# Pre-norm graph attention: the normalised rows turned by VectorE blocks and DMA instead of TensorE

## The edit

The three transposes of a sample on TensorE are gone. VectorE turns the normalised rows by 32x32 blocks into `h_blocks`, two samples side by side; four transfers write them to DRAM and one brings them back as `hT_in` for both samples. ScalarE makes `hT_hi` and GpSimd makes `hT_lo`, each for two samples in one instruction, out of SBUF. The input ring of x has four slots instead of eight, and x is loaded a second time into `x_res`, where GpSimd adds the output bias in place, for the residual. The PSUM bank of the transposes goes to a second context bank. The q/k tiles are spread as 1, 2, 1, 2, and the order of work within a step changes on SyncE, GpSimd, ScalarE and VectorE. The head (first loads, splitting of the weights) is ordered anew.

```diff
+LEAD_N = 11
+LEAD_B = 10
+LEAD_S = 8
+LEAD_X = 14
+LAG_F = 1
+LAG_S = 3
...
+    X_RING = 4
+    SHARE = [[0], [1, 2], [3], [4, 5]]
+    TILE = [(0, 0), (1, 0), (0, 1), (1, 1), (1, 2), (0, 2)]
...
+    SPLIT_HI_AT = (START + 4, START + 4, START + 5, START + 6)
+    SPLIT_LO_AT = (START + 5, START + 5, START + 6, START + 7)
...
+        x_in = sb("x_in", [P, X_RING, H])
+        x_res = sb("x_res", [P, X_RING, H])
+        h_blocks = sb("h_blocks", [P, Q, C, 2, W])
+        hT_in = sb("hT_in", [P, Q, C, 2, W])
+        h_turned = nc.dram_tensor("h_turned", (Q, W, Q, C * 2 * W), F32, kind="Internal").ap()
...
-        ps_ctx = psum("ps_ctx", [P, 512])
-        ps_hT = psum("ps_hT", [P, 512])
+        ps_ctx = [psum(f"ps_ctx{i}", [P, 512]) for i in range(2)]
...
 # SyncE
+            def load_x_again(it, s):
+                if inside(it, s):
+                    here = at(it, s)
+                    wait(sp, out_ready, count(it, s, plus=1 - X_RING))
+                    sp.dma_start(x_res[:, s % X_RING, :], x[bass.ds(here, 1), :, :].rearrange("b p n -> (b p) n")).then_inc(x_res_loaded[s % X_RING], 16)
...
+            def turn_h_out(it, s):
+                read, made = [held(sp, v) for v in (pairs(it, s, 16), count(it, s, plus=1))]
+                wait(sp, hT_loaded, read)
+                wait(sp, h_blocks_ready, made)
+                for i in range(Q):
+                    sp.dma_start(h_turned[:, :, i, :].rearrange("j a n -> a j n"),
+                                 h_blocks[i * W:(i + 1) * W, :, :, :, :].rearrange("a j c u b -> a j (c u b)")).then_inc(h_turned_out, 16)
+            def turn_h_in(it, s):
+                split, out_there = [held(sp, v) for v in (pairs(it, s), pairs(it, s, 16 * Q, 16 * Q))]
+                wait(sp, hT_split, split)
+                wait(sp, h_turned_out, out_there)
+                sp.dma_start(hT_in[:].rearrange("p i c u b -> p (i c u b)"),
+                             h_turned.rearrange("j a i n -> (j a) (i n)")).then_inc(hT_loaded, 16)
...
+            def step(it, s):
+                if s % 2:
+                    turn_h_out(it, s + LEAD_B)
+                store(it, s - LAG_S)
+                load_x(it, s + LEAD_X)
+                load_x_again(it, s)
+                load_adj(it, s + LEAD_ADJ)
...
+                if s % 2:
+                    turn_h_in(it, s + LEAD_B)
+                turn(it, s)
...
 # GpSimd
+            def hT_to_lo(it, s):
+                wait(pool, hT_hi_ready, pairs(it, s, plus=1))
+                pool.tensor_tensor(hT_pair(hT_lo, s), hT_landed(), hT_pair(hT_hi, s).bitcast(F32),
+                                   ALU.subtract).then_inc(hT_split, 1)
...
             def step(it, s):
+                add_bf(it, s - LAG_F)
+                make_mask(it, s + 2)
                 normalise(it, s)
-                make_mask(it, s + 2)
-                add_bf(it, s + LEAD_X)
                 norm_factors(it, s + LEAD_M)
+                if s % 2 == 0:
+                    hT_to_lo(it, s + LEAD_S)
...
 # ScalarE
             def hT_to_hi(it, s):
+                wait(act, v_ready, count(it, s, plus=2 - RING))
+                wait(act, hT_loaded, pairs(it, s, 16, 16))
+                act.activation(hT_pair(hT_hi, s), hT_landed(), ACT.Copy).then_inc(hT_hi_ready, 1)
...
             def step(it, s):
                 exps(it, s)
                 ctx_to_hi(it, s - LAG_C)
+                drain_qk(it, s, slice(0, 1 - s % 2))
                 layer_norm(it, s + LEAD_N)
-                drain_qk(it, s)
-                hT_to_hi(it, s + LEAD_H)
+                if s % 2 == 0:
+                    hT_to_hi(it, s + LEAD_S)
+                drain_qk(it, s, slice(1 - s % 2, 2))
...
 # TensorE
-                wait(pe, cT_split, count(it, s))
+                wait(pe, cT_split, count(it, s, plus=-1))
...
-                for c in range(C):
-                    last = pe.transpose(hT_bank(it, s)[:, c * P:(c + 1) * P], h_rows[:, s % 2, c * P:(c + 1) * P], ident[:])
-                last.then_inc(hT_ready, 1)
...
-                        wait(pe, hT_split, count(it, g * GROUP, plus=GROUP))
+                        wait(pe, hT_split, pairs(it, g * GROUP, plus=GROUP // 2))
...
 # VectorE
+            def turn_h_blocks(it, s):
+                wait(dve, h_turned_out, pairs(it, s, 16 * Q))
+                wait(dve, h_ready, count(it, s, plus=1))
+                dve.transpose(h_blocks[:, :, :, s % 2, :].rearrange("p j c b -> p c j b"),
+                              h_rows[:, s % 2, :].rearrange("p (c j b) -> p c j b", c=C, j=Q)).then_inc(h_blocks_ready, 1)
...
             def step(it, s):
+                turn_h_blocks(it, s + LEAD_B)
+                row_moments(it, s + LEAD_M)
                 drain_v(it, s + LEAD_V)
                 invert_sums(it, s)
                 split_context(it, s - LAG_C)
-                qk_to_lo(it, s)
-                turn_blocks(it, s)
-                hT_to_lo(it, s + LEAD_H)
-                residual(it, s - LAG_C)
-                mask_and_max(it, s + 1)
-                row_moments(it, s + LEAD_M)
+                if s % 2:
+                    turn_blocks(it, s)
+                    qk_to_lo(it, s, slice(0, 1))
+                    mask_and_max(it, s + 1)
+                    residual(it, s - LAG_C)
+                else:
+                    qk_to_lo(it, s, slice(0, 1))
+                    turn_blocks(it, s)
+                    qk_to_lo(it, s, slice(1, 2))
+                    residual(it, s - LAG_C)
+                    mask_and_max(it, s + 1)
```

More of the change, by code:

```diff
@@ L70, in bass_preln_graph_attention @@
     LOOPS = (B - LEAD_M - FIRST) // RING
-    SPLIT_AT = (START + 5, START + 6, START + 7, START + 10)
+    LOOPS_SP = (B - LEAD_X - FIRST) // RING
+    SPLIT_HI_AT = (START + 4, START + 4, START + 5, START + 6)
+    SPLIT_LO_AT = (START + 5, START + 5, START + 6, START + 7)
     ZERO_AT = START + 7
-    AFTER, END = FIRST + RING * LOOPS, B + LAG_C
+    END = B + LAG_C
     with ExitStack() as ctx:
@@ L142, in bass_preln_graph_attention @@
         b_loaded = sem("b_loaded")
-        x_loaded = [sem(f"x_loaded{i}") for i in range(RING)]
+        x_loaded = [sem(f"x_loaded{i}") for i in range(X_RING)]
+        x_res_loaded = [sem(f"x_res_loaded{i}") for i in range(X_RING)]
         adj_loaded = [sem(f"adj_loaded{i}") for i in range(2)]
@@ L155, in bass_preln_graph_attention @@
         h_ready = sem("h_ready")
-        hT_ready = sem("hT_ready")
+        h_blocks_ready = sem("h_blocks_ready")
+        h_turned_out = sem("h_turned_out")
+        hT_loaded = sem("hT_loaded")
         hT_hi_ready = sem("hT_hi_ready")
@@ L196, in lap, with pairs @@
             return it * (RING // ring) + (s // ring + 1)
+        def pairs(it, s, per=1, plus=0):
+            return it * (RING // 2 * per) + (s // 2 * per + plus)
         def wait(eng, semaphore, value):
@@ L209, in inside, with run, hT_pair, hT_landed @@
             return not isinstance(it, int) or 0 <= s < B
-        def run(eng, step):
+        def run(eng, step, loops=LOOPS):
             for s in range(START, FIRST):
                 step(0, s)
-            with eng.Fori(0, LOOPS) as it:
+            with eng.Fori(0, loops) as it:
                 for s in range(FIRST, FIRST + RING):
                     step(it, s)
-            for s in range(AFTER, END):
+            for s in range(FIRST + RING * loops, END):
                 step(0, s)
+        def hT_pair(parts, s):
+            return parts[:, :, s % RING:s % RING + 2, :].rearrange("p c u (i b) -> p c u i b", i=Q)
+        def hT_landed():
+            return hT_in[:].rearrange("p i c u b -> p c u i b")
         def group_tiles(it, s):
@@ L226, in group_tiles @@
             return [(t, it * (2 * TILES) + (g * TILES + t)) for t in SHARE[(s + 1) % GROUP]]
-        def hT_bank(it, s):
-            return ps_ctx if isinstance(it, int) and s < RING and s % 2 else ps_hT
         def tile_bank(t):
@@ L283, in load_x @@
                     here = at(it, s)
-                    wait(sp, x_bf_ready, count(it, s, plus=1 - RING))
-                    wait(sp, h_ready, count(it, s, plus=1 - RING))
-                    sp.dma_start(x_in[:, s % RING, :], x[bass.ds(here, 1), :, :].rearrange("b p n -> (b p) n")).then_inc(x_loaded[s % RING], 16)
+                    wait(sp, h_ready, count(it, s, plus=1 - X_RING))
+                    sp.dma_start(x_in[:, s % X_RING, :], x[bass.ds(here, 1), :, :].rearrange("b p n -> (b p) n")).then_inc(x_loaded[s % X_RING], 16)
+            def load_x_again(it, s):
[3 more added lines that the diff above has]
+                    sp.dma_start(x_res[:, s % X_RING, :], x[bass.ds(here, 1), :, :].rearrange("b p n -> (b p) n")).then_inc(x_res_loaded[s % X_RING], 16)
             def load_adj(it, s):
@@ L301, in store @@
             def store(it, s):
+                if not inside(it, s):
+                    return
                 here = at(it, s)
@@ L311, in turn @@
                 r = s % 2
```

(134 more changed lines are left out.)

28 lines of the change are left out of this document (10 added, 18 removed).

## The program it belongs to

```python
h = jnp.maximum(_layernorm(x, axis=-1), 0.0)
q = _heads(h @ Wq + bq); k = _heads(h @ Wk + bk); v = _heads(h @ Wv + bv)
scores = jnp.einsum('bhqd,bhkd->bhqk', q, k) / np.sqrt(HEAD_SIZE)
bias = jnp.where(adj, 0.0, -9000000000000000.0)[:, None]
probs = jax.nn.softmax(scores + bias, axis=-1)
ctx = jnp.einsum('bhqk,bhkd->bhqd', probs, v)
ctx = ctx.transpose(0, 2, 1, 3).reshape(B, S, H)
return x + (ctx @ Wf + bf)
```

## The kernel as it stood

| what | value |
|---|---|
| time, median of 3 runs | 1180.68 us (1179.8 to 1181.12) |
| the profiled execution: its time, its span | 1179.75 us, 1178.0 us |
| TensorE matmul busy | 1138.3 us (97%) |
| VectorE busy | 893.6 us (76%) |
| ScalarE busy | 693.9 us (59%) |
| GpSimd busy | 546.8 us (46%) |
| share of the chain of waits on the transposes (`ps_hT`) | 3.2% of the span |
| block transpose of the probabilities, 128x768 (VectorE) | 979 ns |
| `hT_lo`, 128x384 (VectorE), two of them in the timeline | 0.52 and 0.56 us |
| add of the output bias, 128x384 (GpSimd) | 1016 ns |
| one load of `pT`: issued, and `context` of that step starts | 600.78 us, 606.64 us |
| DMA, 400 to 800 us | share 0.48, 135 GB/s |
| DMA, 0 to 10 us | share 0.78, 235 GB/s |
| granted TensorE clock, 400 to 800 us | 1.00 |

### Its profile

One profiled execution on the slowest core, in us unless ns is written; L12 is line 12 of the kernel. 1 busy time (PEld: TensorE's weight loads), 2 busy tenths in 40 slices (PEclk: granted clock), 3 DMA queues, 4 the chain that ended last, 5 costly groups with the idle time before them and its releaser, 6 DMA issues.

```text
span 1178.0 us, 27323 instructions
## 1 busy us (share of the span) xinstructions
PE 1138.3 (97%) x7104; PEld 984.2 (84%) x7104; DVE 893.6 (76%) x2982; ACT 693.9 (59%) x2216; POOL 546.8 (46%) x1287
## 2 busy tenths in 40 slices
PE   5899999999999999999999999999999999999985
PEld 4788888888888888888888888888888888888874
DVE  7687877787877787877787877787877787877663
ACT  7656566556566556566556566556566556566442
POOL 4445444545444545444545444545444545444431
PEclk9999999999999999999999999999999999999998
DMA  5145444445444545444545444445444455444454
GB/s 165 52 134 151 126 132 127 145 136 149 127 129 127 145 136 149 127 129 127 145 136 149 127 129 128 144 136 149 127 129 127 144 136 149 128 128 114 120 134 114
DMA packets 136346, 156.21 MB, mean 133 GB/s; under 512 B 15744, under 2 KB 119936, under 8 KB 136320
## 3 DMA queue, kind: packets, MB, share of 16 engines
q1 hardware_dynamic: 136320, 155.91, 47.8%
HBM read 80.35 MB, written 75.50 MB: 132 GB/s over the span
## 4 chain that ended last, share of the span: by engine, by line
PE 92%; ACT 3%; DVE 2%; DMA 1%; issue 1%; POOL 0%; SPq 0%; DVEq 0%; POOLq 0%; ACTq 0%
PE ps_qk L497 35%; PE ps_out L497 18%; PE ps_v L497 16%; PE ps_sc L514 11%; PE ps_ctx L526 8%; PE ps_hT L538 3%; ACT shared L441 2%; DMA x_in<-in_x_dram 1%; DVE cT_lo L632 0%; DVE k_parts L663 0%; POOL shared L408 0%; DMA shared<-turned 0%; ACT cT_hi L469 0%; DVE hT_lo L654 0%; DVE shared L647 0%
## 5 line engine op out<-in xcount | busy, mean ns | idle before, releaser
L441 ACT ACTIVATE shared<-shared,neg_max 128x128 f32<-128x128 f32 x768 | 297.9, 389 | 358.1 <-DVE neg_max L623 358.1
L378 POOL TENSOR_TENSOR rstd<-var_eps,minus_half 128x1 f32<-128x1 f32 x128 | 75.5, 590 | 503.9 <-DVE var_eps L613 503.9
L408 POOL TENSOR_SCALAR shared<-shared,inv_sum 128x128 f32<-128x128 f32 x768 | 271.4, 375 | 62.4 <-DVE inv_sum L640 59.1
L497 PE MATMUL ps_qk<-hT_hi,w_hi 128*128 128x512 f32 x576 | 243.9, 423 | 7.7 <-DVE hT_lo L654 6.1
L497 PE MATMUL ps_qk<-hT_lo,w_hi 128*128 128x512 f32 x576 | 228.0, 396 | 0.0
L497 PE MATMUL ps_qk<-hT_hi,w_lo 128*128 128x512 f32 x576 | 227.9, 396 | 0.0
L663 DVE SCALAR_TENSOR_TENSOR k_parts<-ps_qk,bias_qk,k_parts 64x512 fp32r<-64x512 f32 x192 | 143.9, 750 | 97.3 <-ACT k_parts L460 95.9
L460 ACT ACTIVATE k_parts<-ps_qk,bias_qk 64x512 fp32r<-64x512 f32 x192 | 131.0, 682 | 84.3 <-PE ps_qk L497 81.8
L623 DVE CUSTOM_DVE_ANT_0 shared<-ps_sc,mask 128x128 f32<-128x128 f32 x768 | 171.2, 285 | 1.9 <-PE ps_sc L514 1.4
L514 PE MATMUL ps_sc<-k_parts,q_parts 128*128 128x256 f32 x1152 | 158.4, 282 | 0.0
L497 PE MATMUL ps_out<-w_hi,cT_hi 128*128 128x384 f32 x384 | 140.2, 365 | 17.9 <-DVE cT_lo L632 14.0
(11 more groups left out here) (44 smaller groups left out, 1782.7 us busy)
## 6 DMA issues: line engine op xcount, KB each, us to landing
turned<-shared SPq DMA_DIRECT2D x512, 96.0 KB, 1.9
shared<-turned SPq DMA_DIRECT2D x128, 384.0 KB, 3.4
x_in<-in_x_dram SPq DMA_DIRECT2D x128, 192.0 KB, 3.2
out_dram<-out_rows SPq DMA_DIRECT2D x128, 192.0 KB, 3.4
adj_in<-in_adj_dram SPq DMA_DIRECT2D x32, 64.0 KB, 2.8
shared<-in_L_gnn_Wq_dram SPq DMA_DIRECT2D x1, 576.0 KB, 6.4
shared<-in_L_gnn_Wk_dram SPq DMA_DIRECT2D x1, 576.0 KB, 7.8
shared<-in_L_gnn_Wv_dram SPq DMA_DIRECT2D x1, 576.0 KB, 7.5
```

The lines of the kernel that those rows point to most:

```text
L378: pool.tensor_tensor(rstd[:, r, :], var_eps[:, r, :], minus_half[:], ALU.pow).then_inc(rstd_done, 1)
L408: last = pool.tensor_scalar(probs[:, s % 2, h, :], probs[:, s % 2, h, :], inv_sum[:, h:h + 1], 1.0, ALU.mult, ALU.mult)
L441: last = act.activation(probs[:, s % 2, h, :], probs[:, s % 2, h, :], ACT.Exp, bias=neg_max[:, h:h + 1], scale=-1.0, accum_out=row_sum[:, ...
L497: last = pe.matmul(o, lhsT, rhs, start=(n == 0), stop=(n == 3 * C - 1))
```

## Timing with the edit

Change in run time: +8.5%.

The changed kernel took 1280.81 us (median of 4 runs, 1278.2 to 1282.35) against 1180.26 us before on the same chip: ratio 1.0849, 95% interval 1.0829 to 1.0869, 100.6 us slower. The profiled execution has a span of 1279.7 us, the one of before 1178.0 us.

What follows compares the result with a forecast made beforehand. The prediction took TensorE as the bound, busy 97% of the span and 92% of the chain of waits. Its sum was 1180.7 - 32 (transposes) + 6 (head) + 3 (low part) = 1157 us, range 1143 to 1184.

Steps and rivals of the forecast that it cites:

- Removing the transposes saves about 32 us: TensorE's stream: three transposes a sample, 37.7 us of the chain, less 5 us of a wait that stays, so about 32 us.
- a wait of 0.17 us in 32 steps: Before ps_out in steps with a single q/k tile: cT_lo ends late, a wait that stays, 5 us in all.
- pT is issued 5.86 us before context needs it: Turning of probabilities: pT lands after 3.4 us, about 2.4 us before context needs it, so no wait expected.
- DMA share 0.72 at about 205 GB/s, no cost: DMA: bytes rise from 1168 to 1744 KB a sample, share from 0.48 to about 0.72; no time added for it.
- The low part on GpSimd costs 3 us in the body: Steady stretch: a pair's low part, 2 us on GpSimd after normalising, costs 0.1 us every four samples, 3 us.
- The head costs 6 us: First q/k tiles need two more transfers (1.9 + 3.4 us and more) and about 1 us of split; part hidden, 6 us.
- The strongest way to slower, 1205 us: Fuller queue and SyncE's in-order waits delay pT of odd samples over 3 us beyond slack; 1205 us; slower overall 0.19.
- 64 us: Slower case's cost in the body: some 1 us and more for each pair of samples, 64 x 1.
- 29 net: Body: about 32 us saved by removing the transposes, less 3 us for the low part on GpSimd.

## Looking back

### Why the prediction was wrong

The main cause of the slowdown is one line of SyncE's order. The change issues the adj load of four samples three steps earlier, just ahead of a turn of probabilities. It waits there for a mask that GpSimd makes a step later, behind a bias add that needs the second load of x, issued by SyncE just before. SyncE stood 49.9 us in 400 us for it, up to 4.9 us at a time, with finished blocks waiting behind. With the adj load alone put three steps later, the changed kernel took 1157.52 us instead of 1280.81 us. With the adj load put early (and the mask made ahead of the normalising) and nothing else changed, the kernel before took 1234.74 us instead of 1179.14 us.

- **Removing the transposes saves about 32 us, about 1.0 us for four samples.** The direction was right, the size too low. With the adj load three steps later four samples take 33.97 us instead of 35.28 us, 1.31 us less, 39.4 us over 120 samples, and that is net of the added traffic. With the second load of x cut to 16 rows as well they take 33.52 us, 1.76 us less, and TensorE is busy 400 of 400 us. The prediction took off a wait of 0.17 us in 32 steps, as one that stays. In the kernel before there is such a wait in two steps of four, so in 64, and in one of the two it is larger: 0.62 us from the transposes to `ps_out`, against 0.25 us where nothing is waited for (rows below the list). With the adj load moved and 16 rows neither wait stayed: from the last q/k matmul to the second one of `ps_out` it is 0.41 us in every step, instead of 0.73 to 1.11 us, which comes to 1.8 us in four samples, all of the gain. How much of the gain is the transposes and how much the second context bank or the new order was not separated.
- **pT is issued 5.86 us before context needs it and lands after 3.4 us, so 2.4 us are spare and no wait is to be expected.** This is the step that failed. The slack was read from the order of before and carried over; SyncE's added transfers were counted (10.75 a sample instead of 7.25) but given no time, and its waits were left out, above all the one before the adj load, whose place relative to the turn the diff moved from lead 8 beside sample s+3 to lead 8 beside sample s. In the trace the turn of that step went out 6.0 us after its blocks were ready, and `context` waited up to 3.5 us, 27.5 us in 400 us. Behind such a wait the granted clock was 0.79 of full speed and two q/k tiles took 5.67 us instead of 4.40 us.
- **DMA share 0.72 at about 205 GB/s, no cost.** The traffic was right: 0.72 and 211 GB/s with the adj load moved, 0.65 and 187 GB/s in the slower kernel. That it costs nothing was wrong. With the second load of x cut to 16 of 128 rows, the time fell by 53.0 us with the mask wait in place and by 14.1 us without it: the cut shortened the outward leg from 2.7 to 2.5 us with the mask wait and from 2.8 to 2.3 us without it, and such a landing costs most while SyncE, which waits for landings in order, sets the pace.
- **The low part on GpSimd costs 3 us in the body.** Wrong, it costs none there: TensorE waited for it only in the head. One instruction for two samples took 1.85 us, near the 2 us estimated.
- **The head costs 6 us.** Mis-sized: 21.7 us measured, 18.6 us with the adj load moved. The first q/k tile starts at 30.8 us instead of 13.9 us. The split of the output weights was not it by itself: put two steps later, it moved the first residual from 86.56 to 86.89 us, because the second pair's transfer back came only at 27.6 us anyway. The two extra transfers, 1.98 and 4.12 us in the chain of waits, are on the head's path, but what sets the rest stays open.
- **The strongest way to slower, 1205 us: SyncE's waits in order delay pT of the odd sample.** The right mechanism at the wrong place, and too small. It looked for the delay in a fuller queue and in the odd samples; SyncE stood for a mask, an operation of GpSimd, before the turn of an even one. The sum does not come out either: 1157 us and 64 us are 1221 us, not 1205.

The larger wait behind the transposes, from the timeline of the kernel before (start us, duration us):

```profile
593.81 0.49 PE L538 MATMUL ps_hT<-ident,h_rows 128*128 128x128 f32 x3
594.43 0.41 PE L497 MATMUL ps_out<-w_hi,cT_hi 128*128 128x384 f32 x1
```

That 1157 us was met almost exactly by the kernel with the adj load moved (1157.52 us) is partly chance: the body gained 39.4 us instead of 29 net, and the head cost 18.6 us instead of 6.

### What to carry to other kernels

A queue that issues in order is a program of its own: when a diff moves one transfer in it, write down for each wait which step of which engine it needs, and what stands behind it. A slack measured before holds only for the order in which it was measured. A load whose buffer is freed late belongs behind the urgent transfer of its step, or as many steps later as its consumer allows.

### What the runs showed that had not been expected

- SyncE itself is a scarce engine here. It issues four outward transfers in about 1.8 us, and in the changed kernel its time outside the listed waits is 5.7 us a sample ((400 - 158.5) / 42.2) for 10.75 transfers, against 3.75 us before ((400 - 229.8) / 45.4) for 7.25: about 0.5 us for each. Even with the adj load moved it waits for blocks only 0.7 us in 400 us, so that kernel, too, has hardly any spare time on SyncE.
- The outward leg of the turning (four transfers of 96 KB) landed in 1.9 us at the median before (135 GB/s), in 2.7 us in the changed kernel (187 GB/s) and in 2.8 us with the adj load moved (211 GB/s); the way back (one of 384 KB) stayed at 3.4 us. The mean traffic alone does not set it: with the adj load moved and 16 rows in the second load it took 2.3 us at 193 GB/s.
- A wait of 3.11 us on TensorE cost 1.27 us more (5.67 - 4.40) in the clock that followed.
